# Sigmoids written by tanh in a gated slot attention layer, and the merge of the scores' matrix moved ahead

## The chip, the cores and the metric

The kernel runs on one core of a Trainium2 chip. The metric is the time of one execution on the device in microseconds (us). A core has five engines with queues of their own: TensorE (PE, with its weight loads PEld), VectorE (DVE), ScalarE (ACT), GpSimd (POOL) and SyncE (SP), which here only starts transfers. Each engine works through its instructions in the order in which they were written, and waits at semaphores for the others.

## The reference

The layer takes 8 sequences of 256 tokens with 256 channels and adds two parts to them, each behind a layer norm. The first is a gated slot attention with 16 heads; the second is a feed-forward part with 4-bit weights, which the change does not touch. The first, cut to what matters:

```python
q, k, v, w = (silu(conv4(h @ W)) for each of Wq, Wk, Wv, Ww)
g = log_sigmoid(h @ Wf1 @ Wf2);  beta = sigmoid(h @ Wb)
w = l2norm(w)                                   # per head
for each token:                                 # a scan, per head
    Sk = Sk * exp(g) + k (x) (beta * w)
    Sv = Sv * exp(g) + (beta * w) (x) v
    o  = softmax(q @ Sk * SCALE) @ Sv
o = o * rsqrt(mean(o * o) + eps) * norm_w * sigmoid(h @ Wg1 @ Wg2 + bg2)
x = x + o @ Wo
```

Since exp(log_sigmoid(z)) is sigmoid(z), three sigmoids are taken: of the decays, of `beta` and of the gate.

## The kernel before, in words

All matrices are float32. The attention works in tiles of 512 tokens (two sequences) of one head: 16 heads by 4 tiles, 64 tiles. The scan over tokens is replaced by eight levels of doubling: at level k blocks of 2^k tokens meet, `halves` holds a level's decays and sources, and `scan` the running ones.

The four engines run a software pipeline that is written out by hand. One call of `step(engine, a, b, c, d)` does, on one engine, a part of four tiles: tile a is new (projections, convolutions, decays), b is one behind (its scores), c two behind (its output mix and gate), and d three behind (norm and output product). The order of work on an engine is the order of the code in its `step`. `run` writes out the first four steps, then a loop over the heads 1 to 15 with four steps in its body (so that each engine takes a branch every fourth tile), then three steps that drain the pipeline.

The parts that the change and the prediction speak of:

- ACT, in `step`: `ahead(func)` (L755) runs a one-element activation to get a function's table loaded early. In a tile ACT runs `ahead(Sigmoid)`, then the sigmoid of the decays from the bank `fb` into `scan` (L827), in the first four tiles also that of `beta` (L831), copies of the transposed levels (`lT`, L800), `tap` of K (L780, the convolution's first tap into `conv`), the gate's sigmoid (L840), `keep_half` (L770), and then `silu` of V into `vT` and of W into `scan` (L793). Much later it runs `ahead(Exp)` and the exponentials of the softmax (L918).
- DVE, in `step`: three back taps of each convolution (`tap_back`, L581, each of the form bank x tap + `conv`), first those of V of tile b, then those of W, K and Q of tile a between the score levels; `ms` (L632) from the row sums that TensorE leaves in the bank `lb`; the own-token products `own_mix` (L642); the last score levels (`sT`, L602) and the copy `mix_next` (L618); then the scores (L694), their maximum `top` and `neg_top`, the gated output `og` (L706), `den_eps` (L709), `alpha` (L720: the diagonal of `a_own`, as four products with the identity that are summed), and last the merge (L725), a predicated copy within `a_own`, which brings two triangles into one matrix.
- POOL, in `step`: first `cut` (L505), two products of the merged `a_own` with the level masks into `a_lev`, which wait for `merged`; then `r` (L527), the mixes `eP` (L514) and the decays and sources of the levels (`grow`, L494 and L497).
- TensorE transposes, projects (L966, into the banks `pj`) and multiplies the levels (L998 and others); at the start of a step it transposes the finished scores `sT` (L1028).

Of the kernel before, what the change touches and what calls it, by code (L numbers as in the profile page):

```python
# [31 lines left out]
P = 128  # L32
# [3 lines left out]
TT = 512  # L36
# [163 lines left out]
def attention(nc, sem, norm, args):  # L200
# [5 lines left out]
    with ctx:  # L206
# [71 lines left out]
        r = sb("r", [P, NC])  # L278
        warm = sb("warm", [P, 2])


# [12 lines left out]
        low_full, low_read = sem("low_full"), sem("low_read")  # L294
        beta_ready = sem("beta_ready")
        wo_ready = sem("wo_ready")
# [87 lines left out]
        with nc.Block() as block:  # L384
# [176 lines left out]
            def _(dve):  # L561
# [4 lines left out]
                def step(dve, a, b, c, d):  # L566
# [102 lines left out]
                    for k in range(LV):  # L669
                        if b is not None:  # L670
                            score(k)
                            if k >= 2:
                                add(k - 1)
                            if k == LV - 1:
                                add(k)
                        if c is not None:
                            mix(k)
                        if k == 3 and a is not None:
                            at_least(dve, wss_ready, a.times(1, 1))
                            at_least(dve, rho1_ready, a.times(1))  # L680
                            dve.tensor_scalar(rho0[:, :], wss[:, :], 1e-6, None, ALU.add).then_inc(rho0_ready, 1)
                        for n, back in taps_after.get(k, ()):
                            if back == 1 and a is not None and a.u == 0:
                                dve.wait_ge(taps_in[n], a.times(4, 16))
                            tap_back(a, n, back)
                        if k == 0 and norm_ahead(a):
                            norm.vector_scale(dve, a.u + 1)
                    if b is not None:

# [11 lines left out]
                    if c is not None:  # L701
# [3 lines left out]
                        at_least(dve, y_full, c.times(2))  # L705
                        dve.tensor_tensor(og[:, :], ob[:, :], gate[:, :], ALU.mult).then_inc(og_done, 1)  # L706
                        at_least(dve, exp_done, c.times(1, 1))
# [4 lines left out]
                    if a is not None:  # L712

                        at_least(dve, own_mix_ready, b.times(1) if b is not None else 0)
                        at_least(dve, scores_ready, a.times(1, -1))
                        if isinstance(a.g, int) and a.u == 0:
                            dve.wait_ge(masks_ready, 9)
                        at_least(dve, own_read, a.times(1, 1))
                        for ch in range(NC):
                            last = dve.scalar_tensor_tensor(prods[:, ch, :], a_own[:, ch, :], 1.0, ident[:, :],  # L720
                                                            ALU.mult, ALU.mult, accum_out=alpha[:, a.u % 2, ch:ch + 1])
                        last.then_inc(alpha_ready, 1)
                        at_least(dve, alpha_ready, a.times(1, 1))
                        dve.sem_inc(mix_seen, 1)
                        dve.copy_predicated(a_own[:, 2:4, :], walk(below[:, :], 0, (0, NS), (1, P)).bitcast(U32),  # L725
                                            a_own[:, 0:2, :]).then_inc(merged, 1)

# [3 lines left out]
            def _(act):  # L731

                def low_copy(g, n, bank):
# [7 lines left out]
                    else:  # L741
                        act.activation(beta[:, :, cols(g, NC)], bank[:, 0:NC * H].rearrange("p (c h) -> p h c", h=H),
                                       ACT.Copy).then_inc(low_read, 1)

                norm.copy_group(act, pj[0], 0, 0, True)
                norm.copy_group(act, pj[1], 0, 1, True)
# [4 lines left out]
                def step(act, a, b, c, d):  # L751
                    def ahead(func):

                        n = (ACT.Sigmoid, ACT.Exp).index(func)
                        act.activation(warm[:, n:n + 1], normw[:, :], func)  # L755

                    def keep_half(i, k):
# [3 lines left out]
                        if k == 0:  # L761
                            at_least(act, silu_done, i.times(4, 1))
                            at_least(act, f_read, i.times(1, 1))
                        else:
# [57 lines left out]
                    if c is not None:  # L822
                        ahead(ACT.Sigmoid)
                    if a is not None:
                        at_least(act, f_full, a.times(1, 1))
                        at_least(act, o_full, a.times(1, -3))
                        act.activation(walk(scan[:, a.u, :], 0, (TT, NS), (1, SEQ)),  # L827
                                       fb[:, :].rearrange("p (s t) -> p s t", s=NS), ACT.Sigmoid).then_inc(f_read, 1)
                        if isinstance(a.g, int):
                            act.wait_ge(low_read, 3 * a.u + 3)  # L830
                            act.activation(beta[:, :, cols(a.u, NC)], beta[:, :, cols(a.u, NC)], ACT.Sigmoid  # L831
                                           ).then_inc(beta_ready, 1)
                    turned(0)
                    tap(a, K)
                    if c is not None:
                        if c.u == 0:
                            act.wait_ge(gatew_in, c.times(8, 32))
                        at_least(act, gate_full, c.times(1, 1))
                        at_least(act, og_done, c.times(1))
                        act.activation(gate[:, :], fb[:, :], ACT.Sigmoid, bias=bias_g[:, :]).then_inc(gate_read, 1)  # L840
                    turned(1)
# [59 lines left out]
                    if c is not None and c.u == 0:  # L901
                        act.wait_ge(wo_in, c.times(4, 16))
                        at_least(act, y_full, c.times(2))
                        act.wait_ge(const_in, 64)
                        act.activation(wo_n[:, :], wo_raw[:, :], ACT.Copy, scale=normw[:, :]).then_inc(wo_ready, 1)
                    if b is not None:
# [540 lines left out]
```

## Time and profile before

| | |
|---|---|
| time, median of 3 runs | 2526.16 us (2525.09 to 2526.91) |
| the profiled execution's own time | 2530.08 us |
| its span, from the first to the last instruction | 2528.4 us |
| busy: PE, PEld, DVE, ACT, POOL | 2159.9, 1593.3, 1839.7, 1654.3, 1448.8 us |
| granted TensorE clock, mean of the span | 0.978 |

The times of instructions are counted from the start of the span. Instructions of one engine overlap a little, so that the next may start up to 0.1 us ahead of the end of the one before. A busy share is an average over the whole span: the attention fills most of it, and the feed-forward part is the last sixth or so. The table doesn't say which engine the others wait for; that is read from the waits in the timelines.

### The profile page before, as it was taken

To read this page: it belongs to the slowest core of one execution; us is meant where nothing else is said; L and a number is where in the kernel's file an instruction comes from. 1 tells how busy PE (TensorE), PEld (TensorE's weight loads), DVE (VectorE), ACT (ScalarE), POOL (GpSimd) and SP (SyncE) were. 2 spreads that over 40 slices of the span, in tenths; PEclk is the share of its full clock that TensorE was granted. 3 is DMA by queue.
4 is the path that set the end of the run, shared out by engine and by line. 5 is a ranking of instruction groups with operands and counts; after the bars stand their busy time and mean duration, and the time that the engine had idled before them with its cause. 6 is when DMAs were issued, how large, how long until landed. Compare 5 with 4: busy or idle time off the path is not lost. (4 is left out here: it accounts for less than half of the span.)

```text
span 2528.4 us, 45486 instructions
## 1 busy us (share of the span) xinstructions
PE 2159.9 (85%) x11776; PEld 1593.3 (63%) x11776; DVE 1839.7 (73%) x4684; ACT 1654.3 (65%) x3953; POOL 1448.8 (57%) x1780
## 2 busy tenths in 40 slices
PE   6888888888888888888888888888888884889999
PEld 3666666666666666666666666666666663455555
DVE  4788888888888888888888888888888885641121
ACT  4777777777777777777777777777777762321111
POOL 4567676767666666666666676767666662110000
PEclk8999999999999999999999999999999995899999
DMA  1000000000000000000000000000000002000000
GB/s 51 4 8 8 8 6 8 5 9 5 9 4 10 4 11 4 11 4 11 4 11 4 11 4 11 4 11 4 11 4 11 4 1 53 1 9 1 8 9 9
DMA packets 50609, 22.42 MB, mean 9 GB/s; under 512 B 18656, under 2 KB 50144, under 8 KB 50400
## 3 DMA queue, kind: packets, MB, share of 16 engines
q1 hardware_dynamic: 50400, 20.55, 3.1%
q14 instruction: 190, 1.56, 0.2%
q8 instruction: 19, 0.31, 0.1%
HBM read 18.44 MB, written 2.10 MB: 8 GB/s over the span
## 5 line engine op out<-in xcount | busy, mean ns | idle before, releaser
L581 DVE SCALAR_TENSOR_TENSOR conv<-pj,taps,conv 128x510 f32<-128x510 f32 (+2 forms) x768 | 578.5, 753 | 65.1 <-issue 32.9
L494 POOL TENSOR_TENSOR scan<-halves,scan 128x256 f32<-128x256 f32 x448 | 324.8, 725 | 410.0 <-ACT halves L770 410.0
L998 PE MATMUL xb<-a_lev,lT 128*128 128x128 f32 x1792 | 298.1, 289 | 174.1 <-DVE part L593 99.8
L998 PEld LDWEIGHTS xb<-a_lev,lT 128*128 128x128 f32 x1792 | 240.9, 191 | 295.4 <-issue 215.3
L966 PE MATMUL pj<-normT,w_in 128*128 128x512 f32 x768 | 375.2, 612 | 42.5 <-DVE conv L581 42.5
L505 POOL TENSOR_TENSOR a_lev<-a_own,masks 128x768 f32<-128x768 f32 (+1 forms) x128 | 264.8, 2090 | 226.5 <-DVE a_own L725 226.5
L514 POOL TENSOR_TENSOR eP<-eT,halves 128x256 f32<-128x256 f32 x448 | 348.0, 783 | 0.2 <-ACT eT L820 0.2
L1017 PE MATMUL xb<-eP,halves 128*128 128x128 f32 x1792 | 295.3, 288 | 38.2 <-POOL eP L514 22.4
L614 DVE COPY_PREDICATED mix_own<-masks,xb 128x256 f32<-128x256 uint32 x448 | 270.8, 604 | 57.3 <-PE xb L1017 57.1
L497 POOL TENSOR_TENSOR scan<-halves 128x256 f32<-128x256 f32 x448 | 310.6, 693 | 0.0
L770 ACT ACTIVATE halves<-scan 128x512 f32<-128x512 f32 x448 | 299.3, 668 | 0.0
L780 ACT ACTIVATE conv<-pj,taps 128x512 f32<-128x512 f32 x256 | 175.0, 684 | 175.7 <-PE pj L966 89.1
L1017 PEld LDWEIGHTS xb<-eP,halves 128*128 128x128 f32 x1792 | 236.9, 192 | 73.0 <-issue 33.0
L966 PEld LDWEIGHTS pj<-normT,w_in 128*128 128x128 f32 x768 | 133.2, 193 | 151.9 <-issue 100.5
L1306 DVE TENSOR_TENSOR inter<-gelu,ffn 128x512 f32<-128x512 f32 x64 | 43.9, 687 | 250.2 <-PE ffn L1389 213.4
L593 DVE TENSOR_TENSOR part<-xb,halves 128x256 f32<-128x256 f32 x384 | 160.5, 418 | 82.5 <-PE xb L998 82.5
L800 ACT ACTIVATE lT<-lb 128x256 f32<-128x256 f32 x512 | 193.8, 378 | 39.5 <-PE lb L982 34.9
L602 DVE TENSOR_TENSOR sT<-sT,part 128x256 f32<-128x256 f32 x448 | 203.8, 455 | 8.7
L1351 ACT ACTIVATE gelu<-ffn 128x512 f32<-128x512 f32 x64 | 38.1, 595 | 241.2 <-PE ffn L1379 241.1
L982 PE MATMUL lb<-ident,halves 128*128 128x128 f32 x896 | 172.3, 274 | 1.4 <-DVE ms L633 1.0
L755 ACT ACT_TABLE_LOAD x128 | 164.2, 1283 | 2.2
L890 ACT ACTIVATE a_own<-sbk,rho 128x128 f32<-128x128 f32 x256 | 73.2, 368 | 102.7 <-PE sbk L1124 101.5
(159 smaller groups left out, 4567.0 us busy)
## 6 DMA issues: line engine op xcount, KB each, us to landing
w_in<-in_L_attn_Ww SPq DMA_DIRECT2D x16, 128.0 KB, 2.2
w_in<-in_L_attn_Wk SPq DMA_DIRECT2D x16, 128.0 KB, 2.2
w_in<-in_L_attn_Wq SPq DMA_DIRECT2D x16, 128.0 KB, 2.3
w_in<-in_L_attn_Wv SPq DMA_DIRECT2D x16, 128.0 KB, 2.3
wo_raw<-in_L_attn_Wo SPq DMA_DIRECT2D x16, 128.0 KB, 2.0
out<-resid SPq DMA_DIRECT2D x4, 512.0 KB, 3.0
resid<-in_L_attn_hidden_states SPq DMA_DIRECT2D x1, 1536.0 KB, 8.2
wf<-in_L_attn_Wf SPq DMA_DIRECT2D x16, 64.0 KB, 1.9
```

What stands on the lines that cost most here:

```text
L494: pool.tensor_tensor(walk(line, 0, (2 * h, P // h), (TT + h, 2), (1, h)), packed(half(i, k)[:, 0:SEQ], k), walk(line, h, (2 * h, P // h), ...
L497: pool.tensor_tensor(walk(line, SEQ, (2 * h, P // h), (TT + h, 2), (1, h)), packed(half(i, k)[:, SEQ:TT], k), walk(half(i, k), 2 * h - 1, ...
L505: pool.tensor_tensor(walk(a_lev[:, low], 0, (NS * P, n), (1, NS * P)), walk(a_own[:, 2], 0, (0, n), (1, NS * P)), walk(masks[:, low, 0], 0 ...
L514: pool.tensor_tensor(packed(eP[:, k, :], k), picked(eT[:, :], k), right(c, k), ALU.mult).then_inc(ep_done, 1)
L581: dve.scalar_tensor_tensor(dst, src, taps[:, n, KW - 1 - back:KW - back], dst, ALU.mult, ALU.add).then_inc(conv_done, 1)
L602: dve.tensor_tensor(picked(sT[:, :], k), picked(sT[:, :], k), packed(part[:, k % 2, :], k), ALU.add).then_inc(add_done, 2 if k == 7 else 1)
L614: dve.copy_predicated(picked(mix_own[:, :, :].rearrange("p c q -> p (c q)"), k), mask_all(k).bitcast(U32), packed(xb[1][:, 0:SEQ], k)).the ...
L770: act.activation(packed(half(i, k), k), moved(i, k), ACT.Copy).then_inc(keep_done, 2 if k == 6 else 1)
L800: act.activation(lT[:, k % 3].rearrange("p c m -> p (c m)"), lb[:, 0:NS * P], ACT.Copy).then_inc(lev_read, 1)
L966: last = pe.matmul(pj[n % 2][:, :], w_in[:, n, k, :], normT[:, k, cols(a.u, TT)], start=(k == 0), stop=(k == KT - 1))
L998: last = pe.matmul(xb[0][:, cols(n)], lT[:, k % 3, n, :], a_lev[:, k, n, :], start=True, stop=True)
L1017: last = pe.matmul(xb[1][:, cols(n)], left(c, k, n if k < 7 else 1 - n), eP[:, k, cols(n)], start=True, stop=True)
```

## The change

The three sigmoids become one half plus one half tanh of half the argument. For the decays, a tanh from the bank into `scan` is followed by a copy of `scan` in place with scale 0.5 and bias 0.5 (a new semaphore `f_ready` tells of it); the same holds for `beta` in the first four tiles. For the gate only the tanh is taken; the one is added in DVE's product `og`, and the half goes into the output weights through `normw_half`. The gate's bias is halved once a head (`bias_half`). On DVE the merge moves from behind `alpha` to in front of the scores.

```diff
@@ DVE, step
+                    if a is not None:
+                        if isinstance(a.g, int) and a.u == 0:
+                            dve.wait_ge(masks_ready, 9)
+                        at_least(dve, own_read, a.times(1, 1))
+                        dve.sem_inc(mix_seen, 1)
+                        dve.copy_predicated(a_own[:, 2:4, :], walk(below[:, :], 0, (0, NS), (1, P)).bitcast(U32),
+                                            a_own[:, 0:2, :]).then_inc(merged, 1)
                     if b is not None:
                         at_least(dve, s_full, b.times(1, 1))
...
-                        dve.tensor_tensor(og[:, :], ob[:, :], gate[:, :], ALU.mult).then_inc(og_done, 1)
+                        dve.scalar_tensor_tensor(og[:, :], gate[:, :], 1.0, ob[:, :], ALU.add, ALU.mult).then_inc(og_done, 1)
...
-                        at_least(dve, own_read, a.times(1, 1))
+                        at_least(dve, merged, a.times(1, 1))
                         for ch in range(NC):
                             last = dve.scalar_tensor_tensor(prods[:, ch, :], a_own[:, ch, :], 1.0, ident[:, :],
                                                             ALU.mult, ALU.mult, accum_out=alpha[:, a.u % 2, ch:ch + 1])
                         last.then_inc(alpha_ready, 1)
-                        at_least(dve, alpha_ready, a.times(1, 1))
-                        dve.sem_inc(mix_seen, 1)
-                        dve.copy_predicated(a_own[:, 2:4, :], walk(below[:, :], 0, (0, NS), (1, P)).bitcast(U32),
-                                            a_own[:, 0:2, :]).then_inc(merged, 1)
@@ ACT
+                act.wait_ge(const_in, 64)
+                act.activation(normw_half[:, :], normw[:, :], ACT.Copy, scale=0.5).then_inc(normw_ready, 1)
...
-                        n = (ACT.Sigmoid, ACT.Exp).index(func)
+                        n = (ACT.Silu, ACT.Exp).index(func)
...
-                            at_least(act, f_read, i.times(1, 1))
+                            at_least(act, f_ready, i.times(1, 1))
...
-                        ahead(ACT.Sigmoid)
+                        ahead(ACT.Silu)
...
-                        act.activation(walk(scan[:, a.u, :], 0, (TT, NS), (1, SEQ)),
-                                       fb[:, :].rearrange("p (s t) -> p s t", s=NS), ACT.Sigmoid).then_inc(f_read, 1)
+                        decays = walk(scan[:, a.u, :], 0, (TT, NS), (1, SEQ))
+                        act.activation(decays, fb[:, :].rearrange("p (s t) -> p s t", s=NS), ACT.Tanh, scale=0.5
+                                       ).then_inc(f_read, 1)
                         if isinstance(a.g, int):
+                            betas = beta[:, :, cols(a.u, NC)]
                             act.wait_ge(low_read, 3 * a.u + 3)
-                            act.activation(beta[:, :, cols(a.u, NC)], beta[:, :, cols(a.u, NC)], ACT.Sigmoid
-                                           ).then_inc(beta_ready, 1)
+                            act.activation(betas, betas, ACT.Tanh, scale=0.5).then_inc(beta_tanh, 1)
+                            act.wait_ge(beta_tanh, a.u + 1)
+                            act.activation(betas, betas, ACT.Copy, scale=0.5, bias=0.5).then_inc(beta_ready, 1)
+                        at_least(act, f_read, a.times(1, 1))
+                        act.activation(decays, decays, ACT.Copy, scale=0.5, bias=0.5).then_inc(f_ready, 1)
...
+                            act.activation(bias_half[:, :], bias_g[:, :], ACT.Copy, scale=0.5).then_inc(bias_ready, 1)
+                            at_least(act, bias_ready, c.g + 1)
...
-                        act.activation(gate[:, :], fb[:, :], ACT.Sigmoid, bias=bias_g[:, :]).then_inc(gate_read, 1)
+                        act.activation(gate[:, :], fb[:, :], ACT.Tanh, scale=0.5, bias=bias_half[:, :]).then_inc(gate_read, 1)
...
-                        act.activation(wo_n[:, :], wo_raw[:, :], ACT.Copy, scale=normw[:, :]).then_inc(wo_ready, 1)
+                        act.activation(wo_n[:, :], wo_raw[:, :], ACT.Copy, scale=normw_half[:, :]).then_inc(wo_ready, 1)
```

What stands on an engine now is seen in the order of its instructions in a step of the loop. The first two pieces are DVE's, from the last score level to the end of the step: before,

```order
L602 TENSOR_TENSOR sT<-sT,part 128x2x128
L618 COPY mix_next<-xb 128x256
L694 SCALAR_TENSOR_TENSOR scores<-w_tok,alpha,sbk 128x128 x4
L698 TENSOR_REDUCE top<-scores 128x4
L700 TENSOR_SCALAR neg_top<-top 128x4
L706 TENSOR_TENSOR og<-ob,gate 128x512
L709 SCALAR_TENSOR_TENSOR den_eps<-den 128x4
L720 SCALAR_TENSOR_TENSOR prods,alpha<-a_own,ident 128x128 x4
L725 COPY_PREDICATED a_own<-below,a_own 128x256
```

and at the same place of the changed kernel,

```order
L605 TENSOR_TENSOR sT<-sT,part 128x2x128
L621 COPY mix_next<-xb 128x256
L697 COPY_PREDICATED a_own<-below,a_own 128x256
L705 SCALAR_TENSOR_TENSOR scores<-w_tok,alpha,sbk 128x128 x4
L709 TENSOR_REDUCE top<-scores 128x4
L711 TENSOR_SCALAR neg_top<-top 128x4
L717 SCALAR_TENSOR_TENSOR og<-gate,ob 128x512
L720 SCALAR_TENSOR_TENSOR den_eps<-den 128x4
L729 SCALAR_TENSOR_TENSOR prods,alpha<-a_own,ident 128x128 x4
```

The merge (`a_own<-below,a_own`) has gone ahead of six groups, and nothing else moved. The order on POOL and on TensorE is the same in both kernels.

The other two are ACT's, from the warm-up of a table to the silu of V: before,

```order
L755 ACT_TABLE_LOAD
L755 ACTIVATE warm<-normw 128x1
...
L827 ACTIVATE scan<-fb 128x2x256
L800 ACTIVATE lT<-lb 128x256
...
L780 ACTIVATE conv<-pj,taps 128x512
L840 ACTIVATE gate<-fb,bias_g 128x512
L800 ACTIVATE lT<-lb 128x256
...
L770 ACTIVATE halves<-scan 128x512
...
L793 ACT_TABLE_LOAD
L793 ACTIVATE vT<-conv 128x512
```

and in the changed kernel,

```order
L762 ACT_TABLE_LOAD
L762 ACTIVATE warm<-normw 128x1
...
L835 ACTIVATE scan<-fb 128x2x256
L844 ACTIVATE scan<-scan 128x2x256
L807 ACTIVATE lT<-lb 128x256
...
L787 ACTIVATE conv<-pj,taps 128x512
L854 ACTIVATE gate<-fb,bias_half 128x512
L807 ACTIVATE lT<-lb 128x256
...
L777 ACTIVATE halves<-scan 128x512
...
L800 ACTIVATE vT<-conv 128x512
```

The load ahead of `vT` is gone, and a copy of `scan` in place has come in behind the tanh of the decays.

## Rows read from the trace of the kernel before

**Rows 1.** Groups on ACT: line, operation, count, then busy us, mean ns.

```profile
L770 ACT ACTIVATE halves<-scan 128x512 f32<-128x512 f32 x448 | 299.3, 668 | 0.0
...
L793 ACT ACT_TABLE_LOAD x65 | 83.4, 1283 | 1.1
...
L755 ACT ACTIVATE warm<-normw 128x1 f32<-128x1 f32 x128 | 26.0, 203 | 1.4
```

**Rows 2.** Timeline, ACT, one tile: start us, us, what, [idle before, who ended it].

```profile
1244.17 1.28 ACT L793 ACT_TABLE_LOAD   x1
1245.46 0.63 ACT L793 ACTIVATE vT<-conv 128x512 f32<-128x512 f32 x1
...
1246.59 0.63 ACT L793 ACTIVATE scan<-conv 128x512 f32<-128x512 f32 x1 [0.23 <-DVE conv L581]
...
1248.71 0.69 ACT L780 ACTIVATE conv<-pj,taps 128x512 f32<-128x512 f32 x1 [0.97 <-PE pj L966]
```

**Rows 3.** Timeline, TensorE, the same tile and the start of the next.

```profile
1230.31 0.65 PE L1028 MATMUL sbk<-ident,sT 128*128 128x128 f32 x4 [0.62 <-DVE sT L602]
...
1246.61 1.98 PE L966 MATMUL pj<-normT,w_in 128*128 128x512 f32 x4 [0.58 <-DVE conv L581]
...
1261.63 0.66 PE L1028 MATMUL sbk<-ident,sT 128*128 128x128 f32 x4 [0.51 <-DVE sT L602]
```

**Rows 4.** Timeline, DVE, the same tile.

```profile
1230.17 0.42 DVE L618 COPY mix_next<-xb 128x256 f32<-128x256 f32 x1
1231.01 1.12 DVE L694 SCALAR_TENSOR_TENSOR scores<-w_tok,alpha,sbk 128x128 f32<-128x128 f32 x4 [0.41 <-PE sbk L1028]
...
1233.67 0.28 DVE L720 SCALAR_TENSOR_TENSOR prods<-a_own,ident 128x128 f32<-128x128 f32 x1
...
1234.75 0.45 DVE L725 COPY_PREDICATED a_own<-below,a_own 128x256 f32<-128x256 uint32 x1 [0.15 <-DVE prods L720]
1235.34 1.53 DVE L581 SCALAR_TENSOR_TENSOR conv<-pj,taps,conv 128x510 f32<-128x510 f32 x2
1237.50 0.16 DVE L632 SCALAR_TENSOR_TENSOR ms<-lb,den_eps 128x2 f32<-128x2 f32 x1 [0.62 <-PE lb L1052]
...
1237.65 0.74 DVE L581 SCALAR_TENSOR_TENSOR conv<-pj,taps,conv 128x506 f32<-128x506 f32 x1
1238.31 1.35 DVE L642 SCALAR_TENSOR_TENSOR prods<-e,w_tok 128x128 f32<-128x128 f32 x1
...
1244.86 1.69 DVE L581 SCALAR_TENSOR_TENSOR conv<-pj,taps,conv 128x508 f32<-128x508 f32 x2
```

**Rows 5.** Timeline, POOL, the same tile.

```profile
1230.93 0.72 POOL L497 TENSOR_TENSOR scan<-halves 128x256 f32<-128x256 f32 x1
1235.36 4.15 POOL L505 TENSOR_TENSOR a_lev<-a_own,masks 128x768 f32<-128x768 f32 x2 [3.71 <-DVE a_own L725]
```

**Rows 6.** Timeline, POOL and DVE, at the first tile's merge.

```profile
46.83 0.72 POOL L494 TENSOR_TENSOR scan<-halves,scan 128x256 f32<-128x256 f32 x1 [2.47 <-ACT halves L770]
46.92 0.94 DVE L725 COPY_PREDICATED a_own<-below,a_own 128x256 f32<-128x256 uint32 x1 [0.15 <-DVE prods L720]
...
47.51 0.91 POOL L497 TENSOR_TENSOR scan<-halves 128x256 f32<-128x256 f32 x1
```

**Rows 7.** Timeline, POOL and DVE, a tile in which the loop turns.

```profile
1293.76 0.72 POOL L497 TENSOR_TENSOR scan<-halves 128x256 f32<-128x256 f32 x1
...
1300.58 1.53 DVE L581 SCALAR_TENSOR_TENSOR conv<-pj,taps,conv 128x510 f32<-128x510 f32 x2 [2.59 <-ACT conv L780]
...
1302.16 0.74 DVE L581 SCALAR_TENSOR_TENSOR conv<-pj,taps,conv 128x506 f32<-128x506 f32 x1
...
1303.39 0.79 POOL L514 TENSOR_TENSOR eP<-eT,halves 128x256 f32<-128x256 f32 x1
1303.44 0.88 DVE L642 SCALAR_TENSOR_TENSOR prods<-e,w_tok 128x128 f32<-128x128 f32 x1
...
1309.25 1.67 DVE L581 SCALAR_TENSOR_TENSOR conv<-pj,taps,conv 128x508 f32<-128x508 f32 x2
```

## What the change will do to the time

> **What bounds the kernel now.** I read the groups of instructions first, to see what ScalarE (ACT) spends on table loads, and then the timelines of the four engines over one tile of the long middle stretch, where the same 31 us repeat. The question for a changed instruction is whether its end releases the next link of the chain that sets the length of a tile. That chain closes on itself. TensorE starts a tile's tail at 1230.31, when VectorE (DVE) has added the last score level [rows 3]. From there DVE is the engine that is waited for: scores, maximum, `alpha`, the three back taps of V, the `own_mix` products, and so on, nearly without a gap, to the last back tap of W at 1244.86 + 1.69 = 1246.55 [rows 4]. Only then does TensorE start the Q projection, at 1246.61, after 0.58 idle on that DVE tap [rows 3]. ACT and GpSimd (POOL) work off what follows the projection, and this leads to the next last score level. So a change gains or loses what it does to the end of W's back taps.
>
> Two stalls inside that DVE stretch matter here. At 1237.50 DVE waits 0.62 for TensorE's row sums (`lb`): a delay of DVE ahead of this point is free up to 0.62. At 1238.31 the first `own_mix` product takes 1.35 in place of 0.28 (the product of the same shape at 1233.67 takes 0.28) [rows 4]. It ends at 1239.66, and POOL's two `a_lev` products, which run from 1235.36 for 4.15, end at 1239.51 [rows 5]. So a DVE instruction that reads two SBUF operands stands still while a POOL product runs, and ends 0.15 behind it. The back taps at 1235.34 run beside the same POOL products at their usual speed; they read one operand from PSUM.
>
> **The table load.** The change takes out the load ahead of `vT`, 65 of 1.283 us [rows 1], 83 us of ACT's busy time. It adds a 128x512 copy of the decays in SBUF, which I price by the copy at L770, 0.668 [rows 1]. Net, ACT has about 0.6 us less per tile. The load stands at 1244.17, and behind it ACT waits twice within the same tile: 0.23 for DVE's W taps ahead of `scan`, and 0.97 for TensorE's Q projection ahead of `conv` [rows 2]. Both waits end by the chain above, so whatever ACT saves in front of them it waits longer there. I take 0. The bounds are 0 and the 1.283 less 0.668, 0.61 a tile. The copy stands ahead of `lT` and the K tap; should their cover fail it would cost up to 0.67.
>
> The row behind the load starts at 1245.46, 0.01 after the load's end [rows 2], so a removed load is worth 1.28 here. The Trainium skill, page "ScalarE: Activation LUTs", section "What ACT_TABLE_LOAD costs", counts a drain of about 1.38 us with each switch, 2.66 in all. By that the 65 loads would be worth 173 us of ACT time, an estimate from that page; the trace has the shorter figure, and both would lie ahead of the same two waits.
>
> **Small edits.** `normw_half` runs once, at the start, where TensorE's first transposes are still to come. `bias_half` is one 128x1 activation a head; such a one takes 0.20 [rows 1], 16 x 0.2 = 3 us at most, and it stands ahead of the same ACT waits: 0. The `beta` extras come in the first four tiles alone. `og` becomes a scalar_tensor_tensor with one operand in PSUM, the form of the back taps (0.74 for 506 elements at 1237.65 [rows 4]). It can gain or lose no more than a few hundredths against the plain product, and DVE is held right behind it in my forecast: 0.
>
> **The merge.** It moves from behind the `alpha` products (1234.75, 0.45, after a wait of 0.15) to in front of the scores. What it does there I work out step by step.
>
> 1. The copy of `mix_next` ends at 1230.59 and the scores start at 1231.01, after 0.41 of waiting [rows 4]. The 0.45 merge would about fit. But POOL is then in its decay products, with the next one starting at 1230.93 [rows 5], and the merge reads two SBUF operands. The first tile shows exactly this meeting: POOL's product ends at 47.55, the merge beside it takes 0.94 and ends at 47.86, 0.31 later, and POOL's next product ends 0.56 after the merge [rows 6]. So here the merge ends near 1230.95 + 0.31 = 1231.26. The scores, queued behind it, and the exponentials that wait for them start 0.2 late, and POOL's last decay product ends near 1231.82.
> 2. `a_lev` is released by the merge alone (3.71 idle on `a_own` [rows 5]). It now starts near 1231.80 instead of 1235.36 and ends 4.15 later, at 1235.95.
> 3. The `alpha` products read `a_own` and `ident`, both in SBUF, as `own_mix` reads two. They would start at 1233.67 + 0.2, in the middle of `a_lev`. So I let them be held: the first ends at 1235.95 + 0.15 = 1236.10 and the four, 0.93 in all before, end at 1236.75. The tiny `den_eps` ahead of them is held too, and TensorE's row sums need it; DVE will ask for those some 0.7 later than the 1237.50 of before, so a delay of theirs up to that is hidden.
> 4. V's first back tap, queued behind `alpha`, starts at 1236.7 instead of 1235.34, +1.36. The 0.62 wait on `lb` takes up part. From first to third back tap without that wait takes 1302.16 - 1300.58 = 1.58 in the tile where the loop turns [rows 7]. So the third starts at 1238.28 against 1237.65: +0.63.
> 5. `own_mix` is now free of `a_lev`, but POOL's next products follow 1.2 behind the third back tap, as they do already in the tile where the loop turns. There the fourth `own_mix` takes 0.88, held by the `eP` product that started at 1303.39 [rows 7]. From the third V tap to the end of W's taps that tile needs 1309.25 + 1.67 - 1302.16 = 8.76; the usual tile needs 1246.55 - 1237.65 = 8.90. So only 0.14 of the 1.07 comes back.
>
> Sum for a usual tile: +0.63 - 0.14 = +0.49. Three of the four tiles of the loop body are of this kind: 15 x 3, and one more ahead of the loop, 46 x 0.49 = +22.5 us.
>
> In the tile where the loop turns, DVE stands idle for 2.59 before V's first tap at 1300.58 [rows 7], while the branch is taken. POOL's last decay product starts there at 1293.76, so by the same steps `a_lev` ends near 1298.8 and `alpha` near 1299.6, inside that idle time. The branch no longer has the merge's 0.6 ahead of it, and ACT's tap of V follows the exponentials, which are 0.2 late. I take V's first tap at about 1300.25, -0.35, times 15: -5 us. The bounds are -0.6 (all that the merge took) and, should the branch be taken only after the held products, 1299.6 + 2.6 = 1302.2, +1.6.
>
> Total: +22.5 - 5 = +17.5. The profiled execution took 2530.08 (span 2528.4, so 1.7 around it), 3.9 above the median of 2526.16. So the profiled time goes to 2547.6 and the median to about **2544 us**, 0.7% slower.
>
> The Trainium skill speaks against the move as well: page "SBUF — State Buffer", section "Who interferes with whom", says that a VectorE instruction with two SBUF inputs and a GpSimd instruction that reads SBUF exclude each other for a whole instruction, whichever issued first going first. The 1.35 and 0.94 above agree. It is why I give the hold in step 3 a high chance, though no row of before has `alpha` beside `a_lev`.
>
> **The rivals.**
> - *The merge pays.* DVE gets `alpha` done without being held, since it comes in between the two `a_lev` products, so that V's taps are unchanged and `own_mix` is free. Then a tile gains 0.14, if POOL follows as in step 5, up to 1.35 - 0.28 = 1.07, if it does not: -6 to -49 us over 46 tiles, 2477 to 2520. For it: the hold at 1238.31 does vanish. Against: `a_lev` runs for 4.15, and `alpha` falls in its middle wherever I put the merge. It decides once `a_lev` ends before `alpha` begins. Chance 0.17.
> - *The table load was on the path.* A tile gains 0.61, and 64 tiles 39 us: 2487, if the merge costs nothing. It decides if ACT, and not DVE, is last at `scan` and the Q `conv`. Against: the two waits in [rows 2]. Chance 0.05. By the Trainium skill's page "ScalarE: Activation LUTs" the gain would be 2.66 - 0.67 a tile, an estimate of 127 us.
> - *The hold moves and costs nothing.* The fourth `own_mix` slips in just ahead of `eP` (its place is within 0.05 in [rows 7]), which gives back 0.88 - 0.28 = 0.6 more and cancels the 0.49: 2521 to 2531. This is also the case that the loads were hidden and the merge is neutral. Chance 0.13.
> - *More turns are lost.* POOL's products get in between two or three of the `own_mix` products, each 0.6 more, 46 x 0.6 = 28 a turn, or the loop's branch waits (+1.6 x 15 = 24 in place of -5). 2556 to 2600. Chance 0.15.
>
> My forecast, 2534 to 2556, has 0.50. The range from 2505 to 2572 leaves out the better part of the first rival, the second, and the tail of the last, together about 0.2. A difference under 0.2% (5 us) can't be told from no change here. Faster 0.22, the same 0.13, slower 0.65.
>
> **What the profile after would show.** Right: the `vT` load gone and ACT's waits ahead of `scan` and the Q `conv` longer by about 0.6 together; the merge at 0.75 or so in place of 0.45; `a_lev` starting some 3.5 us earlier; the first `alpha` product (or `den_eps`) near 2 us long; no wait on `lb` ahead of `ms`; the first `own_mix` at 0.28 and the fourth at 0.88; a usual tile near 31.8. Wrong: `alpha` at 0.28 throughout, or a tile shorter than 31.3. I would be most wrong if the turns of DVE and POOL fall otherwise than in the loop's turning tile.

## The result, and the profile after

The changed kernel takes 2550.31 us (median of 4, 2548.13 to 2552.44) against 2525.62 for the kernel before (median of 4): a ratio of 1.0098, 95% interval 1.0081 to 1.0116. It is 24.7 us slower, where the prediction had 17.5. The profiled execution took 2552.44 (span 2550.7, granted clock 0.978 as before).

First ACT's groups, to be held against [rows 1]: line, operation, count, then busy us, mean ns, and idle before them with its releaser.

```profile
L932 ACT ACTIVATE e<-scores,neg_top 128x128 f32<-128x128 f32 x256 | 99.6, 390 | 77.4 <-DVE neg_top L711 77.4
...
L800 ACT ACTIVATE scan<-conv 128x512 f32<-128x512 f32 x64 | 40.4, 631 | 61.2 <-DVE conv L584 61.2
...
L844 ACT ACTIVATE scan<-scan 128x512 f32<-128x512 f32 x64 | 40.3, 629 | 1.9
...
L800 ACT ACT_TABLE_LOAD x1 | 1.3, 1283 | 0.0
```

Of the 65 loads at silu one is left, and 64 copies of 629 ns have come. ACT is busy 1604.4 us in place of 1654.3. The freed time lies ahead of `lT`, where ACT waits 76.2 us for TensorE in place of 34.9, and ahead of W's silu (`scan`), where it waits 61.2 for DVE in place of 10.5. The longer wait ahead of the exponentials (77.4 in place of 35.8) is not part of it: the exponentials wait for `neg_top`, which the merge delays, and e1 below doesn't have it. In one tile, against [rows 2]:

```profile
1255.98 0.62 ACT L800 ACTIVATE vT<-conv 128x512 f32<-128x512 f32 x1
1257.14 0.38 ACT L807 ACTIVATE lT<-lb 128x256 f32<-128x256 f32 x1 [0.54 <-PE lb L996]
1258.55 0.63 ACT L800 ACTIVATE scan<-conv 128x512 f32<-128x512 f32 x1 [1.02 <-DVE conv L584]
...
1260.67 0.69 ACT L787 ACTIVATE conv<-pj,taps 128x512 f32<-128x512 f32 x1 [0.97 <-PE pj L980]
```

The wait ahead of `conv`, for TensorE's Q projection, is as long as before (0.97 [rows 2]).

The same tile on DVE, against [rows 4] and two lines of the kernel before that stand between those:

```profile
1232.88 0.17 DVE L700 TENSOR_SCALAR neg_top<-top 128x4 f32<-128x4 f32 x1
...
1233.60 0.15 DVE L709 SCALAR_TENSOR_TENSOR den_eps<-den 128x4 f32<-128x4 f32 x1
```

```profile
1241.84 0.88 DVE L697 COPY_PREDICATED a_own<-below,a_own 128x256 f32<-128x256 uint32 x1
1242.62 1.11 DVE L705 SCALAR_TENSOR_TENSOR scores<-w_tok,alpha,sbk 128x128 f32<-128x128 f32 x4
...
1244.48 0.60 DVE L711 TENSOR_SCALAR neg_top<-top 128x4 f32<-128x4 f32 x1
...
1245.60 1.80 DVE L720 SCALAR_TENSOR_TENSOR den_eps<-den 128x4 f32<-128x4 f32 x1
1247.32 0.28 DVE L729 SCALAR_TENSOR_TENSOR prods<-a_own,ident 128x128 f32<-128x128 f32 x1
...
1248.16 1.52 DVE L584 SCALAR_TENSOR_TENSOR conv<-pj,taps,conv 128x510 f32<-128x510 f32 x2
1249.60 0.15 DVE L635 SCALAR_TENSOR_TENSOR ms<-lb,den_eps 128x2 f32<-128x2 f32 x1
...
1249.73 0.73 DVE L584 SCALAR_TENSOR_TENSOR conv<-pj,taps,conv 128x506 f32<-128x506 f32 x1
1250.39 0.28 DVE L645 SCALAR_TENSOR_TENSOR prods<-e,w_tok 128x128 f32<-128x128 f32 x1
...
1251.02 0.87 DVE L645 SCALAR_TENSOR_TENSOR prods<-e,w_tok 128x128 f32<-128x128 f32 x1
...
1251.93 1.03 DVE L650 TENSOR_TENSOR mix_own<-ident,own_mix 128x512 f32<-128x512 f32 x1
...
1256.80 1.71 DVE L584 SCALAR_TENSOR_TENSOR conv<-pj,taps,conv 128x508 f32<-128x508 f32 x2
```

On POOL, against [rows 5, 6], and on TensorE, against [rows 3]:

```profile
1241.69 0.73 POOL L497 TENSOR_TENSOR scan<-halves,scan 128x256 f32<-128x256 f32 x1 [1.75 <-ACT halves L777]
1242.38 0.91 POOL L500 TENSOR_TENSOR scan<-halves 128x256 f32<-128x256 f32 x1
1243.25 4.13 POOL L508 TENSOR_TENSOR a_lev<-a_own,masks 128x768 f32<-128x768 f32 x2
...
1250.96 0.79 POOL L517 TENSOR_TENSOR eP<-eT,halves 128x256 f32<-128x256 f32 x1
```

```profile
1241.65 0.66 PE L1042 MATMUL sbk<-ident,sT 128*128 128x128 f32 x4 [0.51 <-DVE sT L605]
...
1273.58 0.66 PE L1042 MATMUL sbk<-ident,sT 128*128 128x128 f32 x4 [0.51 <-DVE sT L605]
```

The merge is held beside POOL's decay products: it ends at 1242.72, 0.30 behind the product that ended at 1242.42. `a_lev` then starts 1.60 behind the tail (1241.65), in place of 5.05, and in its 4.13 DVE is held twice: `neg_top` takes 0.60 in place of 0.17, and `den_eps` 1.80 in place of 0.15, to 1247.40, where `a_lev` ends at 1247.38. `alpha` comes after it, free. The wait on `lb` ahead of `ms` is gone, the first `own_mix` is at 0.28, the fourth at 0.87, and `mix_own` at 1.03 in place of 0.69. From tail to tail the tile takes 31.93, against 1261.63 - 1230.31 = 31.32 [rows 3].

The tile in which the loop turns, against [rows 7], on DVE and on ACT:

```profile
1308.36 0.60 DVE L711 TENSOR_SCALAR neg_top<-top 128x4 f32<-128x4 f32 x1
...
1311.83 0.28 DVE L729 SCALAR_TENSOR_TENSOR prods<-a_own,ident 128x128 f32<-128x128 f32 x1
...
1313.11 1.53 DVE L584 SCALAR_TENSOR_TENSOR conv<-pj,taps,conv 128x510 f32<-128x510 f32 x2 [0.99 <-ACT conv L787]
```

```profile
1312.39 1.27 ACT L787 ACTIVATE conv<-pj,taps 128x512 f32<-128x512 f32 x2 [1.75 <-issue]
```

The wait of 2.59 before V's first tap has become 0.99, but `alpha` now ends 5.61 behind the start of the scores, against 3.59 before (medians of the turning tiles).

### The profile page after: what moved, and what is told of

Same layout as the page of the kernel before. It is cut to its first block and busy times, and to the rows that moved or that the text cites. A ratio compares the mean times of both kernels' runs of the same rounds, so it can differ in the third digit from the quotient of the medians.

```text
span 2550.7 us, 45519 instructions
## 1 busy us (share of the span) xinstructions
PE 2176.1 (85%) x11776; PEld 1588.8 (62%) x11776; DVE 1962.0 (77%) x4684; ACT 1604.4 (63%) x3972; POOL 1463.5 (57%) x1780
## 5 line engine op out<-in xcount | busy, mean ns | idle before, releaser
L500 POOL TENSOR_TENSOR scan<-halves 128x256 f32<-128x256 f32 x448 | 343.3, 766 | 0.0
L517 POOL TENSOR_TENSOR eP<-eT,halves 128x256 f32<-128x256 f32 x448 | 329.6, 742 | 0.0
L807 ACT ACTIVATE lT<-lb 128x256 f32<-128x256 f32 x512 | 193.9, 379 | 81.6 <-PE lb L996 76.2
L530 POOL TENSOR_TENSOR r<-ms,minus_half 128x4 f32<-128x4 f32 x64 | 64.5, 1008 | 203.9 <-DVE ms L636 203.9
```

The lines of the kernel that those rows point to most:

```text
L500: pool.tensor_tensor(walk(line, SEQ, (2 * h, P // h), (TT + h, 2), (1, h)), packed(half(i, k)[:, SEQ:TT], k), walk(half(i, k), 2 * h - 1, ...
L517: pool.tensor_tensor(packed(eP[:, k, :], k), picked(eT[:, :], k), right(c, k), ALU.mult).then_inc(ep_done, 1)
L807: act.activation(lT[:, k % 3].rearrange("p c m -> p (c m)"), lb[:, 0:NS * P], ACT.Copy).then_inc(lev_read, 1)
```

## The experiments

Each experiment was timed beside the kernel before, whose medians there were 2522.71 to 2527.18, and its ratio goes by those. The tile lengths in the table are the distances between the first score instructions of successive tiles, as medians over the rounds of the loop: the tile that follows the turn, the two after it, and the tile in which the loop turns. They are a finer measure than the whole times: behind the last scores 437 to 446 us follow in the profiled executions, most of it the feed-forward part, and they differ also where an edit doesn't reach them.

| run | us | ratio, 95% interval | after turn, two more, turn |
|---|---|---|---|
| before | 2525.62 | 1 | 31.33, 31.30, 31.44, 33.03 |
| the change | 2550.31 | 1.0098 [1.0081, 1.0116] | 31.93, 31.93, 31.92, 32.96 |
| e1 tanh only | 2527.4 | 1.0002 [0.9993, 1.0011] | 31.37, 31.32, 31.46, 32.94 |
| e2 merge only | 2550.09 | 1.0091 [1.0076, 1.0106] | 31.91, 31.91, 31.91, 32.96 |
| e3 alpha, merge before og | 2507.93 | 0.9929 [0.9915, 0.9942] | 31.34, 31.12, 31.12, 32.48 |
| e4 identity in PSUM | 2518.06 | 0.997 [0.9958, 0.9983] | 31.25, 31.20, 31.21, 33.16 |
| e5 den_eps first | 2552.4 | 1.0108 [1.0093, 1.0124] | 31.93, 31.93, 31.93, 33.18 |
| e6 POOL behind mix_own | 2513.13 | 0.9955 [0.9941, 0.9968] | 31.53, 31.39, 31.34, 32.06 |
| e7 both of these | 2495.05 | 0.9886 [0.987, 0.9901] | 31.25, 31.10, 31.05, 32.20 |
| e8 e3 with sigmoids | 2502.09 | 0.9912 [0.9897, 0.9928] | 31.15, 31.07, 31.11, 32.44 |
| e9 e7 with sigmoids | 2506.83 | 0.9934 [0.9921, 0.9948] | 31.05, 31.04, 31.05, 32.94 |
| e10 e3, copy behind lT | 2505.0 | 0.9924 [0.991, 0.9937] | 31.16, 31.07, 31.12, 32.52 |
| e11 top in PSUM | 2549.9 | 1.0104 [1.0088, 1.012] | 31.93, 31.92, 31.92, 32.98 |
| e12 e7, copy behind lT | 2493.85 | 0.987 [0.985, 0.9891] | 31.06, 31.06, 31.05, 32.22 |

My theory was that the whole loss is the merge's: POOL's `a_lev`, released early, runs into DVE's work ahead of V's taps. The rivals were a cost or gain of the tanh form, and other causes of single waits.

**e1 and e2, the two halves apart.** e1 is the change with the merge put back behind `alpha`; e2 is the kernel before with the merge moved alone:

```diff
 # e2, DVE: ahead of the scores
+    dve.copy_predicated(a_own[:, 2:4, :], ..., a_own[:, 0:2, :]).then_inc(merged, 1)
     ... scores, top, neg_top, og, den_eps, alpha ...
-    dve.copy_predicated(a_own[:, 2:4, :], ..., a_own[:, 0:2, :]).then_inc(merged, 1)
```

> Theory (the merge's place is the whole loss: beside POOL's a_lev products DVE's neg_top, den_eps and alpha are held; the table load was hidden): with the merge back behind alpha and the tanh kept, a usual tile is 31.3 to 31.45 us again, ACT waits about 0.6 us longer ahead of scan and the Q conv, and only the ramp and the drain gain, some 3 us: 2519 to 2526 us. Rival A (the copy of the decays or the tanh costs the time): 2540 us or more. Rival B (the load was on the path, its gain covered by the merge's loss): about 2487 us.

> Sigmoids as before, the merge in front of the scores. Theory: the whole loss is here, and without the 3 us that the tanh gains in the ramp and the drain: 2549 to 2556 us, neg_top 0.6, den_eps 1.8, a usual tile 31.9. Rival A (the copy or the tanh costs the time): 2523 to 2529 us.

ACT in e1:

```profile
L930 ACT ACTIVATE e<-scores,neg_top 128x128 f32<-128x128 f32 x256 | 99.5, 389 | 35.8 <-DVE neg_top L703 35.8
...
L798 ACT ACTIVATE scan<-conv 128x512 f32<-128x512 f32 x64 | 40.3, 630 | 61.3 <-DVE conv L584 61.3
```

e1 can't be told from no change, and e2 repeats the loss and its tiles to 0.02. With the loads gone ACT waits longer ahead of `scan` in e1, and no longer than before ahead of the exponentials. So the loads were worth nothing in this order of work, the small edits cost nothing, and the loss is the merge's. The gain of a few us that the theory gave e1 is not there.

**e3 and e8, another order.** The same idea (release `a_lev` earlier) without the meeting: `den_eps` goes ahead of the scores, `alpha` and the merge come behind `neg_top`, ahead of `og`. e3 has tanh, e8 the sigmoids.

```diff
+    dve.scalar_tensor_tensor(den_eps[:, :], ...)
     ... scores, top, neg_top ...
+    last = dve.scalar_tensor_tensor(prods[:, ch, :], a_own[:, ch, :], 1.0, ident[:, :], ...)
+    dve.copy_predicated(a_own[:, 2:4, :], ...).then_inc(merged, 1)
     ... og ...
-    dve.scalar_tensor_tensor(den_eps[:, :], ...)
-    last = dve.scalar_tensor_tensor(prods[:, ch, :], a_own[:, ch, :], 1.0, ident[:, :], ...)
-    dve.copy_predicated(a_own[:, 2:4, :], ...).then_inc(merged, 1)
```

> Tanh kept; den_eps goes ahead of the scores, alpha and then the merge stand behind neg_top and ahead of og. Theory: nothing with two SBUF operands is left on DVE between the merge and own_mix, so neg_top, den_eps and alpha take 0.17, 0.15 and 0.28; a_lev starts 0.7 us earlier than in the kernel before, own_mix is held 0.7 less, and a usual tile gains up to 0.46 (what TensorE's first score level allows): 2497 to 2512 us. Should the 0.7 be lost to the products that POOL starts next: 2520 to 2525 us. Rival A: 2540 us or more.

> The order den_eps, scores, top, neg_top, alpha, merge, og with the sigmoids as before, three table loads a tile. Theory (the load is hidden, the order is all): like the same order with tanh, 2504 to 2513 us. Rival F (once DVE is faster the load is on the path): 2516 us or more.

e3's timeline on DVE, from `neg_top` to `own_mix`:

```profile
1224.37 0.17 DVE L709 TENSOR_SCALAR neg_top<-top 128x4 f32<-128x4 f32 x1
1224.49 0.29 DVE L718 SCALAR_TENSOR_TENSOR prods<-a_own,ident 128x128 f32<-128x128 f32 x1
...
1225.57 0.45 DVE L723 COPY_PREDICATED a_own<-below,a_own 128x256 f32<-128x256 uint32 x1 [0.15 <-DVE prods L718]
...
1226.83 1.53 DVE L584 SCALAR_TENSOR_TENSOR conv<-pj,taps,conv 128x510 f32<-128x510 f32 x2 [0.24 <-ACT conv L787]
...
1229.80 0.68 DVE L645 SCALAR_TENSOR_TENSOR prods<-e,w_tok 128x128 f32<-128x128 f32 x1
```

From `neg_top` on nothing is held but the first `own_mix`, and that for 0.4 in place of the 1.07 of before (`den_eps`, now ahead of the scores and beside POOL's decay products, takes 0.48 to 0.59 and not the 0.15 of the theory): `a_lev` (4.14 from 1226.18 there) now runs beside `og` and the back taps, which have one operand in PSUM. Both kernels are faster than before, e8 by 0.9%, 2 us under the range of its theory. Their intervals overlap; what differs is the tile after the turn, 31.34 with tanh and 31.15 without. That was not foreseen, and e10 takes it up.

**e4 and e5, what `alpha` is held by.** e5 moves `den_eps` ahead of the merge. e4 does that too, and lets TensorE write the identity into a free part of the PSUM bank `xb`, from where `alpha` reads it. The edit of e4, in short:

```diff
-    dve.scalar_tensor_tensor(prods[:, ch, :], a_own[:, ch, :], 1.0, ident[:, :], ...)
+    dve.scalar_tensor_tensor(prods[:, ch, :], a_own[:, ch, :], 1.0, xb[1][:, SEQ:SEQ + P], ...)
+    last = pe.transpose(xb[1][:, SEQ:SEQ + P], ident[:, :], ident[:, :])
```

> The merge stays in front of the scores; den_eps goes ahead of the merge, and alpha reads its identity from a PSUM bank (one transpose more a tile), so that it has one SBUF operand. Theory (two SBUF operands are what is held): alpha runs beside a_lev at about 0.34 each, only neg_top is held (0.6), V's first tap is at most 0.6 late and the wait on lb takes that up: a tile is 31.2 to 31.4, 2514 to 2530 us. Rival C (it is the early a_lev or the late scores themselves that cost the time, whatever alpha reads): 2545 to 2555 us.

> The changed kernel with den_eps moved ahead of the merge, nothing else. Theory (any DVE instruction with two SBUF operands behind neg_top is held till a_lev's second product is done): den_eps takes at most 0.6, and the first alpha product takes over the hold, 1.8 to 2.0; a usual tile stays at 31.9 and the time at 2544 to 2554 us. Rival D (it is the late den_eps that costs the time, through TensorE's row sums): 2515 to 2530 us.

In e5 `den_eps` is out of `a_lev`'s way (0.59), and the first `alpha` product takes the hold; the tile stays:

```profile
1246.23 1.93 DVE L731 SCALAR_TENSOR_TENSOR prods<-a_own,ident 128x128 f32<-128x128 f32 x1
```

So it doesn't matter which of the two stands there. In e4 the four products run beside `a_lev` (4.14 from 1255.64) at 0.27 to 0.28 each; the first of them:

```profile
1257.99 0.27 DVE L732 SCALAR_TENSOR_TENSOR prods<-a_own,xb 128x128 f32<-128x128 f32 x1
```

With that hold gone the usual tiles are 0.7 shorter than in e5, from which e4 differs only in where the identity lies and in the transpose that puts it there, and the kernel is 0.3% faster than before. (The turning tile, which the theory left out, is not shorter: 33.16.) So the second SBUF operand was the cause. The Trainium skill, page "SBUF — State Buffer", section "Who interferes with whom", says too that a VectorE instruction with at most one SBUF input, outside the two-port modes, doesn't contend with GpSimd.

**e6 and e7, what gives `own_mix` its turns.** POOL's first `eP` waits for `mix_own`, in e6 on the changed kernel, in e7 on e4:

```diff
     at_least(pool, mix_full, c.times(LV))
+    at_least(pool, diag_done, c.times(1, 1))
```

> The changed kernel with one wait more: POOL starts its eP products only when DVE's mix_own is done. Theory (what own_mix gains by the earlier a_lev is given back to POOL's next products): the fourth own_mix goes from 0.88 to 0.28 and mix_own from 1.03 to 0.69, V's third tap stays as late as in the changed kernel, and a usual tile loses some 0.9, to 31.0 to 31.2: 2504 to 2518 us. Rival E (POOL has no room and its levels come late): 2535 us or more.

> The kernel with alpha's identity in PSUM, and POOL's wait for mix_own. Theory: DVE is held nowhere but at den_eps and neg_top (0.4 each), and a usual tile is limited by TensorE's first score level, 30.9 to 31.1: 2498 to 2512 us. If the holds at own_mix were covered by something else: 2514 to 2522 us as without the wait.

e6 on DVE and POOL:

```profile
1229.99 0.29 DVE L646 SCALAR_TENSOR_TENSOR prods<-e,w_tok 128x128 f32<-128x128 f32 x1
...
1230.32 0.69 DVE L651 TENSOR_TENSOR mix_own<-ident,own_mix 128x512 f32<-128x512 f32 x1
...
1234.34 1.29 DVE L618 COPY_PREDICATED mix_own<-masks,xb 128x256 f32<-128x256 uint32 x1 [0.18 <-PE xb L1032]
```

```profile
1231.18 0.80 POOL L517 TENSOR_TENSOR eP<-eT,halves 128x256 f32<-128x256 f32 x1 [1.22 <-DVE mix_own L651]
```

The fourth `own_mix` and `mix_own` are back at 0.29 and 0.69, 0.93 less, and the usual tiles are 0.4 to 0.6 shorter, not 0.93: DVE now waits for TensorE at the next levels (0.18 here), and from the third V tap to the end of W's taps 8.18 to 8.37 are left of 8.77, where 0.93 less would be 7.84 (medians). In the turning tile, which the theory left out, it is 7.83, and that tile is 0.90 shorter. So the theory missed the usual tile, and its time lies within the range by luck.

The two repairs don't add up in e7: it takes 55 us off the changed kernel, where e4 takes 32 and e6 37. Its time is 3 us under the range of its theory, though of the usual tiles only one is as short as forecast (31.05). The holds at `own_mix` were not covered by something else.

**e9, e10 and e12, what the tanh form is worth once DVE is not held.** e9 is e7 with sigmoids; e10 is e3 and e12 is e7 with the copy of the decays behind the first `lT`:

```diff
     act.activation(decays, ..., ACT.Tanh, scale=0.5)
-    act.activation(decays, decays, ACT.Copy, scale=0.5, bias=0.5)
     turned(0)
+    act.activation(decays, decays, ACT.Copy, scale=0.5, bias=0.5)
```

> The changed kernel with all three waits of DVE and POOL taken away (den_eps ahead of the merge, alpha's identity in PSUM, POOL's eP behind mix_own), but the sigmoids as before. Theory, the tanh form is worth nothing or costs a little (in the order with alpha and merge ahead of og it cost 5.8 us, 0.2 of them in the tile that follows the turn of the loop): 2486 to 2495, against 2495.1 with tanh, and the tile after the turn 0.1 to 0.2 shorter than the 31.25 there. Rival G, the table load at vT, now that DVE waits less, has come onto the path: 64 tiles x up to 0.6, 2500 to 2535.

> The kernel with alpha and merge ahead of og and with tanh (2507.9), but the decays' copy one place later on ACT, behind the first copy of the transposed level (lT). Theory, the copy's price is what it holds up: lT, and behind it TensorE's first level. The tile after the turn of the loop then goes from 31.34 back to 31.15, 16 x 0.2 = 3 us, so 2502 to 2506. Rival H, the copy costs because the decays are late for keep_half and POOL's products, wherever lT stands: the tile stays at 31.3 or more, and the time at 2507 to 2510.

> The fastest version so far (with tanh; den_eps ahead of the merge, alpha's identity in PSUM, POOL's eP behind mix_own; 2495.1) and the decays' copy one place later, behind the first lT. Theory, the copy's price lies in the one tile that follows the turn of the loop, and there alone: that tile from 31.25 to 31.05 to 31.15, the tile of the turn stays at 32.2 and the other two at 31.1, so 16 x 0.15 = 2.4 less: 2490 to 2494, ratio 0.986 to 0.989. Rival K, without the copy ahead of it the tile of the turn falls back to the 32.94 that it has with the sigmoids: 2500 to 2506.

In e10 and e12 the tile after the turn goes from 31.34 to 31.16 and from 31.25 to 31.06: the copy's price was that one tile, where it holds up `lT`. The whole times differ by 2.9 and 1.2, with intervals that overlap. Rival K falls: the turning tile stays at 32.22.

e9 missed: its three usual tiles are as short as e12's, but the turning tile is 0.74 longer than e7's (medians). Over the 14 turns in the loop that is 11.2 us; the usual tiles give back 4.2, and of the 10.0 between the two profiled executions 3.8 lie behind the last scores. In the turning tile of e9, on ACT, TensorE and DVE:

```profile
405.03 0.69 ACT L786 ACTIVATE conv<-pj,taps 128x512 f32<-128x512 f32 x1 [1.38 <-issue]
...
408.15 0.58 ACT L833 ACTIVATE scan<-fb 128x512 f32<-128x512 f32 x1
...
411.52 1.28 ACT L799 ACT_TABLE_LOAD   x1
...
413.81 0.63 ACT L799 ACTIVATE scan<-conv 128x512 f32<-128x512 f32 x1
```

```profile
408.78 1.13 PE L1087 MATMUL fb<-g1T,wg 128*128 128x512 f32 x2 [0.67 <-ACT scan L833]
```

```profile
412.12 1.65 DVE L582 SCALAR_TENSOR_TENSOR conv<-pj,taps,conv 128x508 f32<-128x508 f32 x2
```

and in e7, on ACT and TensorE:

```profile
403.48 1.26 ACT L791 ACTIVATE conv<-pj,taps 128x512 f32<-128x512 f32 x2 [1.74 <-issue]
...
407.17 0.58 ACT L839 ACTIVATE scan<-fb 128x512 f32<-128x512 f32 x1
```

```profile
408.45 1.02 PE L1099 MATMUL fb<-g1T,wg 128*128 128x512 f32 x2
```

Rival G names the load at `vT` (411.52), and the trace speaks against it: W's silu behind the load starts 0.04 after DVE's last tap of W (413.77), so it still waits for DVE and not for the load. The time is lost ahead of the load. ACT has a second idle time of 1.38 there, between its two first taps behind the turn, and the decays come late for it: they start 11.2 behind the scores, 9.6 in e7. TensorE waits 0.67 for them ahead of the gate's projection and the first score level (0 in e7), DVE waits for that level, and W's last tap is done 0.72 later than in e7 (8.55 against 7.83 from the third V tap; medians). That is nearly the whole 0.74. The second idle time stands at each turn of all four kernels with sigmoids (1.36 to 1.82) and at none of the kernels with tanh; the profile names no releaser for it, and what makes it stays open. No run takes it away by itself, so this path is read from the trace and not tested.

**e11, what limits the turning tile.** The changed kernel with `top` in PSUM; the edit in short:

```diff
-    dve.tensor_reduce(top[:, :], scores[:, :, :], AX.X, ALU.max)
-    dve.tensor_scalar(neg_top[:, :], top[:, :], -SCALE, None, ALU.mult)
+    dve.tensor_reduce(xb[1][:, SEQ:SEQ + NC], scores[:, :, :], AX.X, ALU.max)
+    dve.tensor_scalar(neg_top[:, :], xb[1][:, SEQ:SEQ + NC], -SCALE, None, ALU.mult)
```

> The changed kernel with the maximum of the scores written to PSUM in place of SBUF, so that neg_top reads one operand there and nothing else moves. Theory, neg_top is held by the first a_lev product, and this makes the exponentials and ACT's tap of V late by 0.43, which is why V's first back tap gains nothing where the loop turns: neg_top back at 0.17; the tile with the turn goes from 32.96 to 32.5 to 32.7, by the 0.35 that the prediction had; the usual tiles stay at 31.9, since den_eps still takes the hold of the second product; 15 x 0.35 = 5, 2543 to 2549. Rival I, V's tap is late there for the branch and not for the exponentials: 32.96 stays, and 2548 to 2553. Rival J, neg_top is held whatever it reads, since it writes SBUF: 0.60 stays, nothing changes.

On DVE and on ACT in a turning tile:

```profile
1310.44 0.16 DVE L712 TENSOR_SCALAR neg_top<-xb 128x4 f32<-128x4 f32 x1
...
1313.90 0.28 DVE L730 SCALAR_TENSOR_TENSOR prods<-a_own,ident 128x128 f32<-128x128 f32 x1
...
1314.94 1.53 DVE L584 SCALAR_TENSOR_TENSOR conv<-pj,taps,conv 128x510 f32<-128x510 f32 x2 [0.75 <-ACT conv L788]
```

```profile
1313.39 1.26 ACT L788 ACTIVATE conv<-pj,taps 128x512 f32<-128x512 f32 x2 [1.11 <-issue]
```

`neg_top` is free again (rival J falls), and the tile stays at 32.98 (my theory falls, rival I stands). ACT's tap of V, the first of the two from 1313.39, is done near 1314.02, half of 1.26 later, and DVE starts only at 1314.94: the releaser that the profile names had long been done. What is left is DVE's own idle time at the turn, which follows its held `alpha`. Counted from the scores, as medians of the turning tiles: in e11 `alpha` ends at 5.61 and the tap starts at 6.58; in the changed kernel 5.61 and 6.55. In e4, where only `neg_top` is held, ACT's tap starts at 5.96 and DVE's at 6.68; in e3, where neither is, DVE's starts at 6.34. So each hold alone is enough to take the gain that e3 has.

## Why the prediction came out as it did

The direction and the range held, and so did the mechanism in the main: POOL's early `a_lev` holds DVE ahead of V's taps. The sum came out too small, 17.5 where the profiled executions differ by 22.4, and some steps missed.

- **The table load** at 0, and **the small edits** at 0: right, shown by e1, and by e2, which has the loss without them. The freed time was to show ahead of `scan` and of the Q `conv`; it shows ahead of `scan` (0.23 to 1.02) and of `lT` (0.54), and the wait at the Q `conv` stays at 0.97.
- **Steps 1 and 2**: the merge took 0.88 (0.75 forecast) and ended 0.30 behind POOL's product, as forecast (0.31), `a_lev` came 3.45 earlier (forecast 3.5), but it started 1.60 behind the tail's start in place of 1.49: POOL's last decay product began 0.73 behind that start (1242.38) and not 0.62 (1230.93 [rows 5]).
- **Step 3**: the hold came, on `den_eps` (1.80), which stands first; `alpha` then ran free. Step 3 had both as held. That `neg_top` is held as well was not in the prediction; in the usual tile it cost nothing (31.92 in e11 without it).
- **Step 4**: V's first tap came 6.51 after the tail's start against 5.03, so +1.48 in place of +1.36, and the third +0.74 in place of +0.63.
- **Step 5**: right. From the third V tap to the end of W's taps 8.78 against 8.90, -0.12 where the prediction had -0.14. The fourth `own_mix` (0.87) and `mix_own` (1.03) take the rest, the same turns as in the loop's turning tile before, so neither "the hold moves and costs nothing" nor "more turns are lost" came. e6, which frees both, gives back 0.4 to 0.6 in a usual tile.
- **The usual tile**: +0.57 (mean of the three) in place of +0.49; over 46 tiles 3.8 us of the difference.
- **The tile in which the loop turns** is the term that was mis-sized: -0.35 forecast, -0.07 measured (medians; e1, without the move, has 32.94, so even that is not the merge's). The loop has 15 passes but turns back only 14 times; over these the tiles are 1.5 us shorter where the sum had 5, so 3.5 of the difference. The held work did end inside the idle time before V's first tap, as forecast, but that idle time did not stay where it was: 0.67 to 0.99 of it still follow the held `alpha`. Together with ACT's tap, which is late through `neg_top` and the exponentials, this keeps V's first tap back: it starts 7.57 after the end of the last level, against 7.74 before and 7.16 in e3, where neither is held (medians of the turning tiles).

The two come to 7.3 where the profiled executions differ from the forecast by 2552.44 - 2547.6 = 4.8. The forecast is nearer than its terms by luck: the first scores come at 76.85 in place of 78.46, and the last tile takes 25.5 in place of 26.7, which the sum did not have. Of the rivals, "the table load was on the path" is refuted by e1, and by its trace the load stays off the path in e9 too. "The merge pays" is refuted as written, but only for this place: with `alpha` ahead of it (e3, e8) or with `alpha`'s operand in PSUM (e4), and with `den_eps` moved in all three, it does pay.

The best version that ran is e12, 2493.85 us, 1.3% under the kernel before; e7 can't be told from it.

## What to carry to other kernels

Before an instruction that releases a long GpSimd product is moved earlier, list what VectorE does in the time that the product will then cover: here each that read two SBUF operands stood until a product ended (`den_eps` 1.80, in e5 the first `alpha` 1.93), a small one with a single SBUF input did too (`neg_top`, 0.60), and moving one out of the way only handed the hold to the next. Putting one operand into PSUM (e4), or having GpSimd start behind the VectorE group (e6), removed it. A table load was worth nothing where its engine waited for another one behind it: 64 loads fewer changed nothing in e1, and with the loads the usual tiles of e9 are as short as e12's.

## What the runs showed of the hardware

- An instruction of 128x4 with a single SBUF input and an SBUF output, `neg_top`, was held beside `a_lev`: 0.60 in place of 0.17, and 0.16 with its input in PSUM (e11). The Trainium skill, page "SBUF — State Buffer", section "Who interferes with whom", has tensor_scalar among the operations that can enter two-port modes and so contend with GpSimd; in this trace it does.
- `den_eps`, 0.15 alone, stood for 1.80 behind a GpSimd product and ended 0.02 behind it: the hold was as long as the rest of the product, however small the VectorE instruction. DVE and POOL took turns at the ends of instructions, also when both had the next one ready (0.88 for the merge, then 0.91 for POOL's 0.72 product).
- The idle time of DVE behind the turn of the loop was 2.58 to 2.91 in the kernel before, where its last instruction ended early, and 0.67 to 0.99 in the changed kernel and e11, where `alpha` was held until late: it is not a fixed time behind the last instruction.
- ACT idled behind the turn ahead of its first tap in every kernel (1.0 to 2.0), and a second time ahead of the next one (1.36 to 1.82) in the four kernels with sigmoids alone.
